# Layer norms kept on ScalarE, W_in prepared by ScalarE and VectorE, and a written-out head and seam in a two-layer kernel

## The edit

Every layer norm, and every other reciprocal square root, is now exp(-0.5 ln(var + eps)) on ScalarE, with no part on VectorE, and stands as a whole ahead of the ternary pieces of its half step. In the head, ScalarE scales the pieces of W_in (`cast`), VectorE accumulates piece times beta (`beta_sum`), and one pair of fp32 matmuls per third remains (`bias`); trigonometric tables and filters come first, and the order of norms, pieces, projections and the first two steps is written out. The accumulator of PSUM that the bias sums held joins the rotation from the start. Staging buffers go from 5 (in the sums) to 8. Layer 2's buffers are laid over those of layer 1 one by one, each with its own wait, so the wait on everything is gone, and the first tile of layer 2 (its quantisation and its up projections) is placed inside the last steps of layer 1.

```diff
+    def rsqrt(tmp, dst, src, n, eps, after):
+        a = act(tmp, src, ACT.Ln, (after, tok_c), scale=1.0 / n, bias=eps)
+        return act(dst, tmp, ACT.Exp, (a,), scale=-0.5)
 
     def ln_stats(pre, j, buf, sink, after):
-        o = 5 * j
-        nmu, var, std, rs, nmr = (ln[pre][:, o + i:o + i + 1] for i in range(5))
-        a = act(sink[:], buf[:], ACT.Identity, after, scale=-1.0 / (32.0 * D), accum_out=nmu)
-        b = act(sink[:], buf[:], ACT.Square, (a,), scale=1.0 / 32.0, bias=nmu, accum_out=var)
-        return act(std, var, ACT.Sqrt, (b, tok_c), bias=eps5)
-    def ln_tiny(pre, j, tok):
-        o = 5 * j
-        nmu, var, std, rs, nmr = (ln[pre][:, o + i:o + i + 1] for i in range(5))
-        a = op("vector", lambda e: e.reciprocal(rs, std), (tok,))
-        return ts(nmr, nmu, rs, 32.0, OP.mult, OP.mult, (a,))
+        nmu, sq, lv, rs, nmr = (ln[pre][:, 5 * j + i:5 * j + i + 1] for i in range(5))
+        a = act(sink[:], buf[:], ACT.Identity, after, scale=-1.0 / D, accum_out=nmu)
+        b = act(sink[:], buf[:], ACT.Square, (a,), bias=nmu, accum_out=sq)
+        b = rsqrt(lv, rs, sq, D, eps5, b)
+        return act(nmr, nmu, ACT.Identity, (b,), scale=rs)
...
-    def ln1_stats(j):
+    def ln1(j):
         t = ln_stats("1", j, xr[j % 4], xn[j % 2], (tok_x[j], F(f"xn{j % 2}")))
-        tok_ln1[j] = ln_tiny("1", j, t)
-    def ln1_norm(j):
-        tok_xn[j] = ln_norm("1", j, xr[j % 4], xn[j % 2], tok_ln1[j])
+        tok_xn[j] = ln_norm("1", j, xr[j % 4], xn[j % 2], t)
...
-    def third(g, pieces):
-        i, fr = 3, F("ps3")
-        mm = ev = None
-        for c in pieces:
-            p = g * 8 + c
-            for h in range(2):
-                mm = op("tensor", (lambda c, p, h: lambda e: e.matmul(
-                    half(i, h), betab[:, c * 128:(c + 1) * 128],
-                    wst[p % 8][:, h * 512:(h + 1) * 512], start=(c == 0), stop=False,
-                    skip_group_check=True))(c, p, h),
-                    (tok_wst[p], tok_bb, fr if c == 0 else None), inc=(h == 1))
-            ev = ts(Wg[g][:, c * D:(c + 1) * D], wst[p % 8][:], gamma_s[:, c:c + 1], None,
-                    OP.mult, after=(tok_wst[p], tok_gm))
...
+    def refill(p):
+        if p + 8 < 24 and tok_cast[p] and tok_acc[p]:
+            wst_load(p + 8, (tok_cast[p], tok_acc[p]))
+    def cast(p):
+        g, c = divmod(p, 8)
+        tok_cast[p] = tok_wg[g] = act(
+            Wg[g][:, c * D:(c + 1) * D], wst[p % 8][:], ACT.Identity,
+            (tok_wst[p], tok_gm, F("tg") if g else None), scale=gamma_s[:, c:c + 1])
+        refill(p)
+    def beta_sum(p):
+        g, c = divmod(p, 8)
+        w = wst[p % 8]
+        tok_acc[p] = stt(acc[g][:], w[:], beta_s[:, c:c + 1], acc[g][:], OP.mult, OP.add,
+                         (tok_wst[p], tok_acc[p - 1] if c else (tok_bt, tok_bin[g])))
+        refill(p)
+    def bias(g):
+        i, fr = rot()
+        mm = None
+        for h in range(2):
+            mm = op("tensor", (lambda h: lambda e: e.matmul(
+                half(i, h), ones_sq[:], acc[g][:, h * 512:(h + 1) * 512], start=True,
+                stop=True))(h), (fr, tok_acc[8 * g + 7], tok_ones), inc=(h == 1))
+        tok_beff[g] = act(beff[g][:], ps[i][:], ACT.Identity, (mm,))
+        free[f"ps{i}"] = tok_beff[g]
+        free[f"stg{5 + g}"] = mm
...
-    ring = (6, 0, 1, 2, 5)
-    jbuf = [ring[k % 5] for k in range(96)]
+    jbuf = [k % 8 for k in range(96)]
     for n in range(32):
-        may = [0, 1, 2] + [b for b in (4, 5, 6) if n < 4 * (b - 3)]
+        may = [0, 1, 2, 7] + [b for b in (4, 5, 6) if n < 4 * (b - 3)]
...
-            ln1_norm(i + 1)
-        if NHALO <= i - 2 < NALL:
-            s2 = ln_stats("2", i - 2, xr[(i - 2) % 4], xpo, (tok_r[i - 2], F("xpo")))
...
-            tok_ln2[i - 2] = ln_tiny("2", i - 2, s2)
-        work(w_a)
-        if NHALO <= i - 2 < NALL:
-            j = i - 2
-            t = ln_norm("2", j, xr[j % 4], xpo, tok_ln2[j])
...
-        if 0 <= i + 2 < NALL:
-            ln1_stats(i + 2)
...
-    table(sqrt_set)
-    ln1_stats(0)
-    ln1_norm(0)
-    ln1_stats(1)
-    third(0, range(8))
-    proj_v(0)
-    third(1, range(0, 4))
-    step(0)
-    filters(0)
-    third(1, range(4, 8))
-    step(1)
-    tok_bo = dma("gpsimd", bo[:], b_out[0, :].partition_broadcast(128))
-    tok_as = dma("sync", asab[:, 0:1], as_i[0, :].partition_broadcast(128))
-    tok_ab = dma("sync", asab[:, 1:2], ab_i[0, :].partition_broadcast(128))
-    filters(1)
-    third(2, range(8))
-    turn.append(3)
-    tok_boh = ts(bo[:], bo[:], 0.5, None, OP.mult, after=(tok_bo,))
-    tok_wo = tuple(dma("gpsimd", Wo[:, c * D:(c + 1) * D], W_out[c * 128:(c + 1) * 128, :])
-                   for c in range(8))
-    for k_ in first:
-        job_load(k_)
...
-    over = sch.everything()
-    tok_nw2 = dma("gpsimd", nw2r[:], nw2_r[0, :].partition_broadcast(128), over)
...
+    def seam(g, mm, t):
+        for b in (("t1_1", "sqj1", "q16_1", "q16_2", "xp1", "xp2", "xq2o0") if g == 1 else
+                  ("xq2o1", "xq1T1")):
+            free[b] = mm
+        if g == 2:
+            tok_nw2.append(dma("gpsimd", nw2r[:], nw2_r[0, :].partition_broadcast(128), (mm,)))
+            free["t2f0"] = free["t2f1"] = (t, tok_xadd[NALL - 1])
...
+    def ln2(j):
+        t = ln_stats("2", j, xr[j % 4], xpo, (tok_r[j], F("xpo")))
+        t = ln_norm("2", j, xr[j % 4], xpo, t)
+        free[f"xr{j % 4}"] = t
+        if j + 4 < NALL:
+            xload(j + 4)
+        tok_st[j] = dma("sync", sc_xp[(j - NHALO) * TILE:(j - NHALO + 1) * TILE, :], xpo[:], (t,))
+        free["xpo"] = tok_st[j]
...
+    def step(i, w_a=0, w_b=0, mean=None):
+        c2 = NHALO <= i - 1 < NALL
+        c1 = i < NALL
+        if c2:
+            f2 = conv_fwd(1, y1[(i - 2) % 2], y1[(i - 1) % 2], tok_y1[i - 2], tok_y1[i - 1])
+            free[f"y1_{i % 2}"] = f2[1][1]
+        if i < NALL and NHALO <= i - 2:
+            residual(i - 2)
+        if mean is not None:
+            mean_a(mean)
+        if c2:
+            p2 = conv_prod(1, f2)
+        if i >= NALL and i - 2 < NALL:
+            if i == NALL:
+                up_dve(0, 0)
+            residual(i - 2)
+        if c1:
+            proj_gate(i, 1)
+        if i == NALL - 2:
+            xp_load(0)
+            tok_nw1.append(dma("gpsimd", nw1r[:], nw1_r[0, :].partition_broadcast(128),
+                               (F("xnT0"),)))
+        if i == NALL - 1:
+            xp_load(1)
+        if mean is not None:
+            mean_b(mean)
+        if i == NALL:
+            up_mm(0, 1, rot()[0])
+        if c2:
+            gate2(i - 1, *conv_inv(p2))
+        if i == NALL:
+            quant1_dve(1)
+            free["r1s1"] = F("xr3")
+            free["t2f3"] = F("K1")
+            up_act(0, 1)
+            up_dve(0, 1)
+            up_mm(0, 2, rot()[0])
+            up_mm(0, 3, rot()[0])
+        if NHALO <= i - 2 < NALL:
+            ln2(i - 2)
+        elif i == 3:
+            xload(5)
+        if i == NALL - 1:
+            quant1_act(1)
+        work(w_a)
+        if i + 2 < NALL:
+            ln1(i + 2)
+        if c1:
+            proj_gate(i, 2)
+            p1 = first_fwd(i)
+        if i + 1 < NALL:
+            proj_v(i + 1)
+        elif i == NALL - 1:
+            free["r1s0"] = F("xr2")
+            free["t2f2"] = F("K0")
+            up_mm(0, 0, rot()[0])
+            up_act(0, 0)
+        if i == NALL - 2:
+            quant1_act(0)
+        work(w_b)
+        if c1:
+            first_inv(i, p1)
+        if i + 1 < NALL:
+            bias_out(i + 1)
+        if i == NALL - 2:
+            quant1_dve(0)
+        elif i == NALL:
+            up_act(0, 2)
+            up_act(0, 3)
+            up_dve(0, 2)
+            up_dve(0, 3)
+        if c2:
+            project_out(i - 1)
...
+    table(sin_set)
+    cast(0)
+    cast(1)
+    trig_sin()
+    beta_sum(0)
+    beta_sum(1)
+    trig_signs()
+    filter_part(0, 0)
+    both(2)
+    filter_part(0, 1)
+    ln1(0)
+    both(3)
+    filter_part(0, 2)
+    both(4)
+    filter_part(1, 0)
+    ln1(1)
+    both(5)
+    filter_part(1, 1)
+    both(6)
+    filter_part(1, 2)
+    both(7)
+    xload(2)
+    xload(3)
+    proj_v(0, False)
+    proj_v(1, False)
+    bias(0)
+    both(8, 9)
+    proj_v_out(0)
+    proj_v_out(1)
+    both(10)
+    ln1(2)
+    both(11, 12)
+    p1 = first_fwd(1)
+    xload(4)
+    both(13, 14)
+    proj_v(2)
+    both(15)
+    ln1(3)
+    bias(1)
+    proj_gate(1, 1)
+    both(16, 17)
+    first_inv(1, p1)
+    proj_gate(2, 1)
+    both(18, 19)
+    p1 = first_fwd(2)
+    both(20, 21)
+    proj_v(3)
+    both(22, 23)
+    ln1(4)
+    first_inv(2, p1)
+    for k_ in first[:4]:
+        job_load(k_)
+    tok_bo = dma("gpsimd", bo[:], b_out[0, :].partition_broadcast(128))
+    tok_as = dma("sync", asab[:, 0:1], as_i[0, :].partition_broadcast(128))
+    tok_ab = dma("sync", asab[:, 1:2], ab_i[0, :].partition_broadcast(128))
```

(181 more changed lines are left out.)

206 lines of the change are left out of this document (86 added, 120 removed).

## What the kernel has to compute

```python
# layer 1, per sequence of 4096 tokens, D = 1024
xn   = (x - mu) * rsqrt(var + eps) * gamma + beta
proj = (xn @ W_in + b_in).reshape(B, T, 3, D)       # v, x1, x2
y = v
for kern, xi in ((k0, x1), (k1, x2)):               # causal filters of 128 taps
    y = _fft_conv(y, kern, T) * xi
x = _layernorm(2 * x + y @ W_out + b_out)
# layer 2, hidden 4096, "bitlinear" = rmsnorm, activations rounded by row, weights to -1, 0, 1
w_q = clip(round(w / mean(|w|)), -1, 1) * mean(|w|)
h = bitlinear(x, norm1_w, w1)
h = act_scale * square(relu(h)) + act_bias
x = _layernorm(x + bitlinear(h, norm2_w, w2))
```

## Baseline

| | |
|---|---|
| profiled execution | 996.1 us, span 994.3 us on the slowest core (962.2 to 994.3) |
| PE busy | 877.9 us (88%) |
| DVE busy | 664.8 us (67%) |
| ACT busy | 618.3 us (62%) |
| POOL busy | 194.2 us (20%) |
| DMA | 141.96 MB, mean 143 GB/s |
| granted TensorE clock of the cores | 0.955 to 0.966 |

### Profiler output for the unedited kernel

The page is one execution under the profiler, slowest core; times in us unless marked ns, Lnnn a source line. Parts: engine busy times, 40 slices in busy tenths (PEclk is TensorE's granted clock), DMA queues, the critical chain, the costliest instruction groups (busy, mean ns, idle before and its releaser), DMA issues.

```text
span 994.3 us, 10542 instructions; the slowest of 8 cores (962.2 to 994.3 us)
## 1 busy us (share of the span) xinstructions
PE 877.9 (88%) x3751; PEld 382.2 (38%) x3784; DVE 664.8 (67%) x962; ACT 618.3 (62%) x822; POOL 194.2 (20%) x247
## 2 busy tenths in 40 slices
PE   5799868989999999989436999999999999999976
PEld 2244323334444343433112444444444444444432
DVE  2525465758678776867317778877778788877762
ACT  3132336666777777745527787777777777778751
POOL 2130321224454456635400000000000000000000
PEclk9799988989999999999857999999999999999998
DMA  9979894989999888845530233223333433333322
GB/s 277 213 203 179 212 235 107 229 212 247 271 257 256 232 236 231 237 143 170 147 85 21 54 85 86 75 61 78 71 78 64 86 85 79 74 61 85 69 53 69
DMA packets 154859, 141.96 MB, mean 143 GB/s; under 512 B 124851, under 2 KB 124979, under 8 KB 154678
## 3 DMA queue, kind: packets, MB, share of 16 engines
q0 software_dynamic: 23472, 83.37, 29.0%
q1 hardware_dynamic: 131334, 57.91, 28.2%
HBM read 102.46 MB, written 12.58 MB: 116 GB/s over the span
## 4 chain that ended last, share of the span: by engine, by line
PE 36%; ACT 22%; DMA 19%; DVE 14%; issue 4%; POOL 3%; SPq 0%; DVEq 0%; ACTq 0%; POOLq 0%
PE ps L887 12%; PE ps L839 10%; ACT r1s L303 7%; DMA stg<-w_t 6%; DMA y2T<-y 5%; PE ps L497 5%; ACT sqj L303 4%; DVE Pb L306 4%; ACT t2f L303 4%; PE ps L584 3%; PE ps L448 3%; DMA xnT<-xn 3%; ACT xn L303 3%; DMA xq2T<-xq2o 2%; DVE t2f L306 2%
## 5 line engine op out<-in xcount | busy, mean ns | idle before, releaser
L839 PE MATMUL ps<-wq,xq1T 128*128 128x512 fp8e4 x1024 | 232.9, 385 | 29.2 <-DMA xq1T<-xq 29.2
L497 PE MATMUL ps<-Wg,xnT 128*128 128x512 bf16 x799 | 187.4, 386 | 4.1 <-DMA xnT<-xn 2.8
L839 PEld LDWEIGHTS ps<-wq,xq1T 128*128 128x128 bf16 x1024 | 100.9, 99 | 154.1 <-issue 26.8
L306 DVE TENSOR_TENSOR t2f<-t2f,nw2r 128x1024 f32<-128x1024 f32 x64 | 77.6, 1213 | 80.0 <-ACT sqj L303 79.9
L887 PE MATMUL ps<-wq2a,xq2T 128*128 128x512 fp8e4 x512 | 117.3, 383 | 11.8 <-DMA xq2T<-xq2o 11.8
L497 PEld LDWEIGHTS ps<-Wg,xnT 128*128 128x128 bf16 x816 | 80.7, 99 | 106.3 <-issue 12.8
L887 PE MATMUL ps<-wq2b,xq2T 128*128 128x512 fp8e4 x512 | 113.1, 379 | 0.0
L139 POOL DMA_DIRECT2D stg<-w_t x128 | 71.5, 559 | 189.5 <-ACT stg L303 90.0
L303 ACT ACTIVATE r1s<-ps,ch 128x1024 f32<-128x1024 f32 x64 | 70.4, 1100 | 36.6 <-PE ps L839 36.6
L303 ACT ACTIVATE stg<-stg 128x1024 f32<-128x1024 f32 x64 | 66.9, 1046 | 37.4 <-DMA stg<-w_t 37.1
L557 PE MATMUL ps<-Pb,trig 128*128 128x512 bf16 x258 | 69.2, 391 | 22.1 <-DVE Pb L306 21.6
(11 more groups left out here) (97 smaller groups left out, 1073.7 us busy)
## 6 DMA issues: line engine op xcount, KB each, us to landing
stg<-w_t POOLq DMA_DIRECT2D x128, 512.0 KB, 7.4
wst<-W_in POOLq DMA_DIRECT2D x24, 512.0 KB, 14.1
xr<-x_own SPq DMA_DIRECT2D x16, 512.0 KB, 9.3
out<-outb SPq DMA_DIRECT2D x16, 512.0 KB, 2.9
sc_xp<-xpo SPq DMA_DIRECT2D x16, 256.0 KB, 9.9
xp<-sc_xp SPq DMA_DIRECT2D x16, 256.0 KB, 3.3
Wo<-W_out POOLq DMA_DIRECT2D x8, 256.0 KB, 15.2
xr<-x_halo SPq DMA_DIRECT2D x2, 512.0 KB, 8.3
```

The costliest lines, as they stand in the source:

```text
L306: return op("vector", lambda e: e.tensor_tensor(out, a, b, o), after)
L497: mm = op("tensor", (lambda h, c: lambda e: e.matmul(half(i, h), xnT[j % 3][:, c * 128:(c + 1) * 128], Wg[g][:, c * D + h * 512:c * D + (h ...
L839: mm = op("tensor", (lambda dc, h, o: lambda e: e.matmul(half(i, h), xq1T[t % 2][:, dc * 128:(dc + 1) * 128], wq1[:, o:o + 512], start=(dc ...
```

## Measured

New time over old: 0.9462, so faster.

The new kernel takes 944.22 us (median of 4 runs, 933.98 to 947.75) against 995.98 us (4 runs, 993.5 to 999.15) for the kernel before: a ratio of 0.9462, 95% interval 0.9383 to 0.954. The prediction was 932 us, between 908 and 960.

A forecast was written before the change was run, and what follows sets the result against it. The prediction took TensorE to bound the kernel wherever it isn't starved, which it is in the head and the seam. Its sum was 995.8 - 35 (head) - 20 (seam) - 8 (middle) = 933 us; predicted 932 us, range 908 to 960.

The forecast's parts named there:

- The seam: Between layers, 475 to 525 us: layer 2's first up projections fill part of 30 idle us of TensorE; 20 us with clock recovery.
- The head: Start of the kernel, loading W_in: moving the fp32 beta sums (45.8 us of TensorE) to VectorE saves 35 us.
- W_in's buffers wait for matmuls: Head, 50 to 75 us: DMA falls to 202 GB/s because W_in's buffers wait while beta sums fill TensorE.
- has room: Head, 50 to 75 us: VectorE, at 7.44 of 25 us, can take over the beta sums.
- 6 of 96: Head: moving the beta sums to VectorE leaves 6 of 96 on TensorE.
- The middle: Layer 1's steps, over 300 us: norms no longer go to VectorE and back behind ternary pieces; 8 us.
- strongest way to the other side: Head to seam: ternary loads set the pace, longer ScalarE norms delay transposes, reused buffers wait; about 1003 us, slower 0.03.
- Layer 2's steady part stays TensorE's: Layer 2 after its start: TensorE remains the bound, so no gain.

## Review

### Why the time came near the forecast, and where the sum was off

**The main cause.** The kernel became 52 us faster first of all because layer 2's first tile now runs inside the last steps of layer 1. With the wait on everything and that tile's work behind it put back, and nothing else changed, the kernel took 0.9772 of the time before instead of 0.9462, 31 us more (19 to 43 by the intervals); the stretch from the start of the 14th transpose y2T (the DMA transpose ahead of the output projection, one per tile) to layer 2's first down matmul went from 81.1 to 109.6 us. The second part is the logarithm and exponential: put alone into the old kernel they brought 15 us (978.04 us, ratio 0.9847). The rest is a head that ends 16 us earlier, less what the deeper staging ring lost. Each of these is what one part brings by itself, and they don't add up: taken out of the new kernel, the logarithm and exponential cost 137 us.

**The seam, forecast as 20 us, was a right mechanism, slightly small.** The forecast read 30 idle us of TensorE between 475 and 525 us and the wait for the last store as their cause. From the 14th y2T to the first down matmul the stretch shrank by 24.3 us, from 105.5 to 81.1. In what is left, the slowest core's chain holds an 11.7 us load of the second norm's weights (nw2r, from 459.4 us), which no run issued earlier.

**The head, forecast as 35 us, is the term that was mis-sized: it measured 16.3 us.** The step that failed is that "W_in's buffers wait for matmuls" and that VectorE "has room" for this work. The forecast took the fp32 matmuls of the beta sums (beta times W_in) for what held the loads of W_in. The old trace didn't say so: its queue waited 37.9 us for VectorE's scalings and 15.6 us for these matmuls, and of the 24.76 us of TensorE between 50 and 75 us the beta sums were 9.0. The forecast left "6 of 96" of them, which counts in two ways: each stands twice in the record, so it is 12 of 96, 9.2 us. With the beta sums put back on TensorE in the new head, the first y2T transpose came 5.3 us later and the run took the same time (949.07 us, ratio 0.9466). So at most 5.3 of the 16.3 us come from moving the sums, and the other 11.0 came with the new order, without it. The last piece of W_in is issued at 68.0 us in the old kernel and at 72.4 us in the new one, where 47.3 of the queue's 56.9 us of waits are for VectorE's sums: the wait only changed its engine. VectorE's wait of 14.8 us for a row of b_in, which looked like the missing piece, wasn't it either; with that load put first the first y2T stayed at 113.5 us and the filters waited for their taps instead. What the two traces show is a rate: up to about the first y2T, the old kernel moved 28.53 MB in 130 us and the new one 23.78 MB in 110 us, 219 and 216 GB/s.

```profile
DMA packets 14411, 28.53 MB, mean 219 GB/s; under 512 B 6931, under 2 KB 7059, under 8 KB 14406
...
stg<-w_t POOLq DMA_DIRECT2D x17, 512.0 KB, 8.1
```

```profile
DMA packets 13036, 23.78 MB, mean 216 GB/s; under 512 B 6776, under 2 KB 6904, under 8 KB 13032
...
stg<-w_t POOLq DMA_DIRECT2D x8, 512.0 KB, 8.1
```

(The first fence is the kernel before, 0 to 130 us, the second the new one, 0 to 110 us.) The difference is mostly nine ternary loads that the new order puts behind the first transpose; 4.75 MB at 219 GB/s are 21.7 us. That this is what the head gained agrees with the rates, but no run moved these nine loads alone, so the cause of the 11.0 us stays open.

**The middle, forecast as 8 us, measured 7.2, for other reasons than one.** It is a sum of a large gain and a large loss. In its good stretches (300 to 350 us) the new kernel's TensorE is busy 50.0 of 50 us and a step takes 20.7 us, its matmuls alone, where the mean step took 23.1 us before. But with 8 staging buffers instead of 5, ternary loads hold up the tile of x that ScalarE needs next. With the old ring of 5 in the new kernel the 13 steps took 273.5 us instead of 293.3, ScalarE waited 3.0 us for tiles of x between 110 and 300 us instead of 34.6 (means of the cores), and the run took 929.42 us, 12 to 15 us less than the change as made. The forecast's strongest way to the other side had named this pressure of the ternary loads, but as a fixed pace of the memory. It was no fixed pace: the same bytes went faster with fewer loads under way.

**Layer 2, forecast as no gain, gained 7.1 us.** "Layer 2's steady part stays TensorE's" took 295.5 busy us of 300 for all that is there; now it is 300.0. The log form alone, in the old order, brought layer 2 from 447.2 to 439.6 us, so what was missing was the wait for values that went through two engines: the scale of the quantised chunk, the last norm's root, or both.

**The norms on one engine are also what lets the order stand.** In the new order the root on ScalarE and the reciprocal on VectorE cost 137 us (1080.94 us), nine times what the log form gains in the old order, because VectorE's queue stands behind a reciprocal while ScalarE works off ternary pieces: 107.1 us of VectorE's time between 130 and 400 us. The written-out order with the old norms would have been 8.7% slower than the kernel before. The log form needs no switching of tables: the new trace has 2 table loads at 1.28 us each, at 1.1 and 16.3 us, and none behind the head's sine. The square root in the new order has the same two, so tables are no part of the difference. The Trainium skill, "ScalarE: Activation LUTs", section "Table sets: the hidden batching unit", says that ln and exp have one set in common; the trace agrees.

**The total.** 35 + 20 + 8 + 0 was forecast and 16 + 24 + 7 + 7 came (mean of the cores). The head's 19 us too much and the 11 us that the seam and layer 2 brought more partly cancel, which is luck: the sum moved by 8 us only, and the total came nearer the forecast than its terms did. The slowest core gained 3 us less than the mean one.

### What to carry to other kernels

When two engines hand a tiny value to and fro, place the pair by what stands behind it in both queues: a 0.17 us reciprocal cost 112 us in 13 steps because matrix work stood behind it, and doing it in two more instructions on the first engine removed the hand-off for good. A wait on everything between two phases, with the first tile's chain behind it, cost about 28 us here; laying the buffers over each other one by one, each with its own wait, lets that tile run inside the phase before. Before counting on a faster stage ahead of a stream of loads, compare the rate of bytes before and after; and don't deepen a prefetch ring without looking at how long the other loads then take to land.

### What was not expected of the hardware

Fewer transfers under way moved more: from 110 to 300 us a core moved 265 GB/s with 5 staging buffers and 241 GB/s with 8, as means of the 8 cores; on the slowest core of each run it was 49.37 MB and 72 ternary pieces against 40.93 MB and 60 (260 and 215 GB/s). Part of this is only that shorter steps ask for more, and the hole that each stalled norm leaves. But the pieces themselves also landed sooner, in 6.2 to 6.7 us (medians of the cores) instead of 7.3 to 11.2. That 8 cores with more loads under way disturb each other more would fit it, and wasn't tried.
